# Attention block on eight cores: scaled 16-bit keys and queries, the output product at its body's end, and five late steps' exponentials computed once

### What does this kernel compute?

```python
def ln(x): return (x - mean(x)) / sqrt(var(x) + 1e-5)
def ffn(x):        # w_gate, w_up (384,128), w_down (128,384): int32, times 1/127
    return (silu(x @ wg.T) * (x @ wu.T)) @ wd.T
def attn(z):       # 16 heads of 64; z (2048,128), wq/wk/wv (128,64), fcq/fck/fcv_w (64,1024)
    q, k, v = z @ wq @ fcq_w + fcq_b, z @ wk @ fck_w + fck_b, z @ wv @ fcv_w + fcv_b
    a = softmax(q_h @ k_h.T / 8) for each head h
    return concat_h(a @ v_h) @ fco_w + fco_b
x = x + 0.5 * ffn(ln(x))
x = x + attn(ln(x))
x = x + 0.5 * ffn(ln(x))     # float32 in and out
```

### What does the change do?

KK, K1, K_below, QQ and QL become 16-bit floats instead of 32-bit ones. To keep them in range, keys and queries are multiplied by factors worked out in the kernel: VectorE takes the largest absolute values of the weights ("tallest"), TensorE transposes them, VectorE reduces them ("ranges"), GpSimd works out three factors, TensorE spreads them over the partitions and VectorE inverts two ("scales"). wk is scaled before the key product, TQ by ScalarE as it is copied, and each exponential multiplies its input by the third factor. The shift has two 16-bit parts with a unit of 32768 in K1, and seven stages instead of six. The product with the output weights moves from the middle of its body of four steps to the body's end, on TensorE and on VectorE, except in the last such body. In steps 54, 56, 58, 60 and 62 ScalarE computes only the 32-bit exponential; VectorE rounds it into Ph, and GpSimd and VectorE wait for that before they take the remainder.

```diff
...
+K_RANGE = 512.0
+Q_RANGE = 32768.0
+SHIFT_UNIT = 32768.0
+SMALLEST = 1e-9
...
-    "H0 4", "wvT 0", "T0 2", "H0 5", "D0 0", "H0 6", "H0 7", "T0 3", "H0 8", "fkT 0", "wvS 0", "D0 1", "H0 9",
-    "H0 10", "MH 0", "H0 11", "T1 0", "D0 2", "TQ 0", "V 0", "K 0", "qp 0", "D0 3", "MH 1", "T1 1", *maxima(0, 0, 2),
+    "H0 4", "wvT 0", "T0 2", "H0 5", "D0 0", "H0 6", "H0 7", "T0 3", "H0 8", "ranges 0", "fkT 0", "wvS 0", "D0 1", "H0 9",
+    "H0 10", "MH 0", "H0 11", "scales 0", "T1 0", "D0 2", "TQ 0", "V 0", "K 0", "qp 0", "D0 3", "MH 1", "T1 1", *maxima(0, 0, 2),
...
-    "biases 0", "H0 4", "wvT 0", "T0 2", "H0 5", "D0 0", "H0 6", "H0 7", "ln1 0", "T0 3", "H0 8", "D0 1", "H0 9",
-    "ln1 1", "H0 10", "D0 2", "H0 11", "ln1 2", "qp 0", "V 0", "K 0", "D0 3", "ln1 3", *maxima(0, 0, 3), "K 1",
+    "biases 0", "H0 4", "wvT 0", "T0 2", "H0 5", "D0 0", "tallest 0", "H0 6", "tallest 1", "H0 7", "ln1 0", "T0 3", "H0 8", "ranges 0", "D0 1", "H0 9",
+    "ln1 1", "H0 10", "D0 2", "H0 11", "scales 0", "ln1 2", "qp 0", "V 0", "K 0", "D0 3", "ln1 3", *maxima(0, 0, 3), "K 1",
...
-    "ln0 0", "ln0 1", "ln0 2", "ln0 3", "HP0 3", "HP0 4", "HP0 5", "HP0 6", "ln1 0", "HP0 7", "HP0 8", "ln1 1",
+    "ln0 0", "ln0 1", "ln0 2", "ln0 3", "HP0 3", "HP0 4", "HP0 5", "HP0 6", "ln1 0", "ranges 0", "HP0 7", "HP0 8", "ln1 1",
...
-           "rewarm", "xb", "shift")
+           "rewarm", "xb", "shift", "tallest")
...
+def out_at_end(cycle):
+    return bool(products_due(cycle)) and cycle != LAST_DOUBLE
...
+    if out_at_end(cycle):
+        room = {"fourth scores": len(units) > 8, "fourth product": 2, "remainders": 0}
...
-    return (maxima_behind(cycle, *UNIT_SLOTS[0:6]) + products_due(cycle) + maxima_behind(cycle, *UNIT_SLOTS[6:]))
+    return maxima_behind(cycle, *UNIT_SLOTS) + products_due(cycle)
...
+ROUNDED_LATE = [t for t in SHARED if t % 2 == 0 and t >= 2 * (TAIL_CYCLE + 1)]
...
-        K_below = sb("K_below", [P, SEQ], F32R)
+        K_below = sb("K_below", [P, SEQ], F16)
...
+        tallest = sb("tallest", [P, 4])
+        bounds = sb("bounds", [1, 4])
+        safe_bounds = sb("safe_bounds", [1, 4])
+        query_terms = sb("query_terms", [1, 3])
+        range_row = sb("range_row", [1, 3])
+        scales = sb("scales", [P, 3])
+        wk_scaled = sb("wk_scaled", [P, DK])
...
-        KK = sb("KK", [P, SEQ], F32R)
-        K1 = sb("K1", [P, SEQ], F32R)
+        KK = sb("KK", [P, SEQ], F16)
+        K1 = sb("K1", [P, SEQ], F16)
...
-        QQ = sb("QQ", [P, BLOCKS * QB], F32R)
-        QL = sb("QL", [P, BLOCKS * QB], F32R)
+        QQ = sb("QQ", [P, BLOCKS * QB], F16)
+        QL = sb("QL", [P, BLOCKS * QB], F16)
...
-        shift = sb("shift", [P, TPB, 2])
-        shift_parts = sb("shift_parts", [P, 2, TPB])
+        shift = sb("shift", [P, TPB])
+        shift_rest = sb("shift_rest", [P, TPB, 2])
+        shift_parts = sb("shift_parts", [P, 2, TPB], F16)
+        first_shift = sb("first_shift", [P, 2, TPB])
...
-                    sp.dma_start(K1[0:DK, tokens(i)].bitcast(F32), KK[0:DK, tokens(i)].bitcast(F32)
+                    sp.dma_start(K1[0:DK, tokens(i)], KK[0:DK, tokens(i)]
...
-                    sp.dma_start(K_below[half(1), tokens(i)].bitcast(F32), KK[0:DK, tokens(i)].bitcast(F32)
+                    sp.dma_start(K_below[half(1), tokens(i)], KK[0:DK, tokens(i)]
...
-                        sp.dma_start(QQ[half(1 - a), queries_of(i, a)].bitcast(F32),
-                                     QQ[half(a), queries_of(i, a)].bitcast(F32)).then_inc(queries_written[i], 16)
+                        sp.dma_start(QQ[half(1 - a), queries_of(i, a)],
+                                     QQ[half(a), queries_of(i, a)]).then_inc(queries_written[i], 16)
...
-                        sp.dma_start(QL[DK + part:DK + part + 1, queries_of(g, a)].bitcast(F32),
+                        sp.dma_start(QL[DK + part:DK + part + 1, queries_of(g, a)],
...
-            fill(nc.gpsimd.memset(K1[DK:SCORE_ROWS, :].bitcast(F32), 1.0), 4)
+            fill(nc.gpsimd.memset(K1[DK:SCORE_ROWS, :], SHIFT_UNIT), 4)
...
+            fill(nc.gpsimd.memset(tallest[:, :], 0.0), 8)
...
                 pool.wait_ge(exp_done, t + 1)
+                if t in ROUNDED_LATE:
+                    pool.wait_ge(rounded, ROUNDED_LATE.index(t) + 1)
                 if t >= RING:
...
                     hidden_lo(i)
+                elif what == "ranges":
+                    wait_emptied(pool, "ranges", 0)
+                    link(nc.gpsimd.tensor_scalar(safe_bounds[:, :], bounds[:, :], SMALLEST, None, ALU.max))
+                    nc.gpsimd.tensor_scalar(range_row[:, 0:1], safe_bounds[:, 1:2], EMBED / K_RANGE, None, ALU.mult)
+                    nc.gpsimd.tensor_scalar(query_terms[:, 0:1], safe_bounds[:, 0:1], float(DK * EMBED), 1.0, ALU.mult,
+                                            ALU.add)
+                    link(nc.gpsimd.tensor_tensor(query_terms[:, 1:2], safe_bounds[:, 2:3], safe_bounds[:, 3:4],
+                                                 ALU.mult))
+                    link(nc.gpsimd.tensor_tensor(query_terms[:, 2:3], query_terms[:, 0:1], query_terms[:, 1:2],
+                                                 ALU.mult))
+                    link(nc.gpsimd.tensor_scalar(range_row[:, 1:2], query_terms[:, 2:3], DK ** 0.5 / Q_RANGE, None,
+                                                 ALU.mult))
+                    nc.gpsimd.tensor_tensor(range_row[:, 2:3], range_row[:, 0:1], range_row[:, 1:2], ALU.mult
+                                            ).then_inc(ranges_ready, 1)
                 elif what == "bv_fo":
...
-                    nc.scalar.copy(TQ[0:DK, :].rearrange("k (p u) -> k u p", u=OWN_TILES), take(
-                        act, what, i)[0:DK, 0:OWN].rearrange("k (u p) -> k u p", u=OWN_TILES)).then_inc(free_of(what, i), 1)
+                    act.wait_ge(scales_ready, 1)
+                    nc.scalar.activation(TQ[0:DK, :].rearrange("k (p u) -> k u p", u=OWN_TILES), take(
+                        act, what, i)[0:DK, 0:OWN].rearrange("k (u p) -> k u p", u=OWN_TILES), ACT.Copy,
+                                         scale=scales[0:DK, 1:2]).then_inc(free_of(what, i), 1)
...
                 act.wait_ge(scores_ready, t + 1)
-                if t >= RING:
+                if t >= RING and t not in ROUNDED_LATE:
                     act.wait_ge(product_done, t + 1 - RING)
...
                     wait_emptied(act, "D0", NTB - 1)
-                nc.scalar.activation(Ph[:, t % RING, :].rearrange("p (k q) -> p k q", k=KPS), scores, ACT.Exp)
+                if t not in ROUNDED_LATE:
+                    nc.scalar.activation(Ph[:, t % RING, :].rearrange("p (k q) -> p k q", k=KPS), scores, ACT.Exp, scale=scales[:, 2:3])
                 if t >= 2:
...
-                                             ACT.Exp).then_inc(exp_done, 1)
+                                             ACT.Exp, scale=scales[:, 2:3]).then_inc(exp_done, 1)
...
-                                     ACT.Exp).then_inc(exp_done, 1)
+                                     ACT.Exp, scale=scales[:, 2:3]).then_inc(exp_done, 1)
...
                 elif stage == 2:
-                    done = total(shift[:, :, 0], tops[:, g, :, 1:3])
+                    done = total(shift[:, :], tops[:, g, :, 1:3])
                 elif stage == 3:
-                    done = nc.vector.tensor_reduce(shift[:, :, 1].bitcast(F32R), shift[:, :, 0:1], AXX, ALU.max,
-                                                   negate=True)
+                    if g >= 2:
+                        dve.wait_ge(shift_written, SHIFT_MOVES * (g - 1))
+                    nc.vector.tensor_scalar(shift_rest[:, :, 0], shift[:, :], 1.0 / SHIFT_UNIT, None, ALU.mult)
+                    done = nc.vector.tensor_scalar(shift_parts[:, 0, :], shift[:, :], 1.0 / SHIFT_UNIT, None, ALU.mult)
                 elif stage == 4:
-                    if g >= 2:
-
-                        dve.wait_ge(shift_written, SHIFT_MOVES * (g - 1))
-                    done = nc.vector.tensor_reduce(shift_parts[:, 0, :].bitcast(F32R), shift[:, :, 0:1], AXX, ALU.max)
+                    done = total(shift_rest[:, :, 1], shift_parts[:, 0, :].unsqueeze(2), negate=True)
                 elif stage == 5:
-                    done = total(shift_parts[:, 1, :], shift[:, :, :])
+                    done = total(shift[:, :], shift_rest[:, :, :])
+                elif stage == 6:
+                    done = nc.vector.tensor_copy(shift_parts[:, 1, :], shift[:, :])
                 done.then_inc(shift_ready if stage == SHIFT_STAGES - 1 else shift_chain, 1)
...
+                elif what == "tallest" and i == 0:
+                    dve.wait_ge(const_ready, 8)
+                    dve.wait_ge(watt_in, 16 * 4)
+                    nc.vector.tensor_reduce(tallest[:, 0:2], w_in[:, 0:2, :], AXX, ALU.max, apply_absolute_value=True)
+                    dve.wait_ge(fc_in["fkT"], 16)
```

(87 more changed lines are left out.)

### What did one profiled run look like?

One profiled execution on the slowest core, in us unless ns is written; L12 is line 12 of the kernel. 1 busy time (PEld: TensorE's weight loads), 2 busy tenths in 40 slices (PEclk: granted clock), 3 DMA queues, 4 the chain that ended last, 5 costly groups with the idle time before them and its releaser, 6 DMA issues.

```text
span 233.4 us, 4368 instructions; the slowest of 8 cores (231.4 to 233.4 us)
## 1 busy us (share of the span) xinstructions
PE 223.2 (96%) x1538; PEld 142.3 (61%) x1538; DVE 155.5 (67%) x373; ACT 175.3 (75%) x252; POOL 164.5 (70%) x128
## 2 busy tenths in 40 slices
PE   7899999999999999999999999999999999999972
PEld 7757678677664656557555665655656564545662
DVE  0699786998686577748747865875776575535442
ACT  2489999877895978688497857959777797997320
POOL 6346752817799789897968969888896986776010
PEclk9999999999999999999999999999999999999999
DMA  5870003253100000000000000000000000000000
GB/s 140 208 185 1 1 3 67 55 120 83 40 3 0 0 3 1 1 3 2 1 3 0 1 5 0 1 5 0 0 3 1 0 1 3 1 2 3 0 0 25
DMA packets 15240, 5.67 MB, mean 24 GB/s; under 512 B 9241, under 2 KB 14514, under 8 KB 15218
## 3 DMA queue, kind: packets, MB, share of 16 engines
q1 hardware_dynamic: 14274, 4.79, 10.5%
q10 hardware_dynamic: 944, 0.59, 1.0%
HBM read 3.09 MB, written 0.13 MB: 14 GB/s over the span
## 4 chain that ended last, share of the span: by engine, by line
PE 87%; DVE 4%; DMA 2%; ACT 2%; issue 2%; POOL 1%; POOLq 0%; ACTq 0%; DVEq 0%
PE banks L1233 14%; PE banks L1234 12%; PE banks L1302 12%; PE banks L1278 11%; PE banks L1048 9%; PE banks L1056 5%; PE banks L1041 5%; PE banks L1121 3%; PE banks L1262 3%; PE banks L1020 3%; DMA X<-in_z 2%; PE banks L1145 2%; PE banks L1157 2%; PE banks L1173 1%; PE banks L1200 1%
## 5 line engine op out<-in xcount | busy, mean ns | idle before, releaser
L540 POOL TENSOR_TENSOR Pl<-work,Ph 128x1024 f16<-128x1024 f32 (+1 forms) x63 | 126.3, 2029 | 23.1 <-ACT work L712 22.8
L833 DVE TENSOR_REDUCE pm<-banks 128x1 f32<-128x512 f32 x128 | 84.9, 687 | 38.1 <-PE banks L1056 23.4
L702 ACT ACTIVATE Ph<-banks 128x1024 f16<-128x1024 f32 x64 | 66.3, 1036 | 25.6 <-PE banks L1234 25.4
L712 ACT ACTIVATE work<-banks 128x1024 f32<-128x1024 f32 x63 | 65.6, 1041 | 0.6 <-POOL Pl L540 0.5
L1233 PE MATMUL banks<-QQ,KK 128*128 128x512 f32 x128 | 54.7, 428 | 1.1 <-DVE QL L898 0.5
L1234 PE MATMUL banks<-QL,K 66*128 66x512 f32 x128 | 50.8, 397 | 0.0
L1278 PE MATMUL banks<-Ph,TT 128*128 128x512 f16 x128 | 38.1, 384 | 0.0
L1048 PE MATMUL banks<-KK,QQ 128*128 128x512 f32 x80 | 36.7, 476 | 0.0
L1233 PEld LDWEIGHTS banks<-QQ,KK 128*128 128x128 f32 x128 | 24.2, 189 | 12.8 <-issue 5.4
L1302 PE MATMUL banks<-Pl,TT 128*32 128x512 f16 x256 | 31.0, 381 | 0.0
L1305 PE MATMUL banks<-Pl,ones 128*32 128x512 f16 x128 | 30.9, 381 | 0.0
(11 more groups left out here) (146 smaller groups left out, 309.0 us busy)
## 6 DMA issues: line engine op xcount, KB each, us to landing
X<-in_z SPq DMA_DIRECT2D x4, 256.0 KB, 7.2
QQ<-QQ SPq DMA_DIRECT2D x16, 64.0 KB, 2.0
fo_u<-in_fco_w SPq DMA_DIRECT2D x1, 512.0 KB
K<-KK SPq DMA_DIRECT2D x4, 128.0 KB, 2.3
K_below<-KK SPq DMA_DIRECT2D x4, 128.0 KB, 2.3
QL<-shift_parts SPq DMA_DIRECT2D x28, 1.0 KB, 2.0
moved_sums<-fo_u SPq DMA_DIRECT2D x28, 1.0 KB, 2.0
fq<-in_fcq_w SPq DMA_DIRECT2D x1, 256.0 KB, 4.1
```

What stands on the lines that cost most here:

```text
L540: nc.gpsimd.tensor_tensor(Pl[:, t % RING, part], Pf[:, t % 2, part], Ph[:, t % RING, part], ALU.subtract).then_inc(lo_ready, 1)
L702: nc.scalar.activation(Ph[:, t % RING, :].rearrange("p (k q) -> p k q", k=KPS), scores, ACT.Exp)
L712: nc.scalar.activation(Pf[:, t % 2, :].rearrange("p (k q) -> p k q", k=KPS), scores, ACT.Exp).then_inc(exp_done, 1)
L833: return nc.vector.reduce_max(pm[:, block_ % 2, tile, chunk:chunk + 1], full, AXX)
```

### How long did it take before?

| | before |
|---|---|
| time, median of 3 runs | 234.57 us (234.4 to 235.75) |
| the profiled execution: its own time, its span | 235.57 us, 233.4 us |
| spans of the eight cores | 231.4 to 233.4 us |
| busy: TensorE / ScalarE / GpSimd / VectorE | 223.2 / 175.3 / 164.5 / 155.5 us |
| remainders on GpSimd (L540) | 63, 126.3 us |
| exponentials (L702 and L712) | 127, 131.9 us |
| maxima on VectorE (L833) | 128, 84.9 us |

### What was predicted before the run?

The prediction took TensorE as the limit, busy all 20 us of a 20 us steady-stage window. Its terms summed as 234.6 - 10 - 1 + 1.5 = 225 us, with a range of 220 to 230.5 us.

### What happened to the run time?

New time over old: 1.023, so slower.

The changed kernel takes 240.07 us (median of 4 runs, 240.0 to 240.27) beside 235.06 us before: ratio 1.023, 95% interval 1.0205 to 1.0254, 5 us slower. The forecast was 225 us. The spans of the profiled execution's cores are 235.5 to 238.2 us.

What follows compares the result with a forecast made beforehand.

Steps and rivals of the forecast that it cites:

- 10 us off the steady stage: Steady stage: four steps go from about 10.0 to 9.15 us, counted as 0.8 us for each of 12.5 groups.
- 1 us off the last twelve steps: Last twelve steps, without maxima: 48 score products lose 0.023 us each, 1.1 us; counted as 1 us.
- 1.5 us for the search of the range: Before the steady stage: ranges and scales add some 2.5 us on VectorE, queries wait for scales; 1.5 us lost.
- the score products get 0.02 us shorter each: Steady stage on TensorE: 16 bits take 18 x 0.023 = 0.41 us off the products of four steps.
- a pair of half-height maxima: Steady stage on TensorE: a pair falls from 0.44 us to one place of 0.22 us, another 0.44 us per four steps.
- The output product's move: Product with the output weights: moving it changes only when its time comes, gain nothing.
- The way to a slower kernel that the prediction named: GpSimd's remainders, crowded by VectorE, stretch from 2.1 to over 2.5 us a step and scales delay keys: 237 us.

Runs made afterwards that it cites:

- run 14: Not a run's label: "run 14 times" counts operations in the kernel before with multiply and copy forms in its shift; 255.34 us, ratio 1.086.
- the kernel with a faster ScalarE: The changed kernel with the exponentials' factor as a constant in the instruction instead of read from a tile; 240.3 us, ratio 1.0245.

### Why was the prediction wrong?

The prediction was 225 us; 240.07 us was measured, so the direction was wrong. It had taken 10 us off the steady stage (steps 0 to 52, in blocks of eight), 1 us off the last twelve steps, and had added 1.5 us for the search of the range.

**The main cause of the slower kernel** is a step that the prediction didn't have. Once a block, a short chain on VectorE works out the shift, the maximum that is subtracted from the scores. The 16-bit shift needs multiplications by 1/32768 and a rounding, which the change writes with VectorE's multiply and copy forms, where the kernel before used reductions only. Such an operation of 128x4 elements takes 0.16 us, but with a remainder of GpSimd running (its subtraction of 128x1024 elements, 2.1 us) it waits until that one ends: the first two took 1.41 and 2.16 us at the first shift of the steady stage, just to the ends of GpSimd's operations. TensorE stood 3.9 us behind them, 3.3 us more than with reductions. In this stand or right behind it, by the core, its granted clock fell to the lower of its two levels, 1.2 GHz, so that score products started 0.43 instead of 0.216 us apart, and 5.1 us were lost in four steps. With the same values made by the reduction form, and nothing else changed, the kernel took 234.1 us instead of 240.07: 6.0 us, more than the 5 us by which the change is slower. With the multiply and copy forms put into the shift of the 32-bit kernel, and nothing else changed, that one went from 234.4 to 255.3 us. The prediction has no term for the shift: its new form and its seventh stage stood at nothing, without a reason.

The Trainium skill has this rule on the page "SBUF — State Buffer", section "Who interferes with whom": VectorE's second pair of ports is GpSimd's, copies, casts and tensor_scalar may take it, the later one "fully blocks" until the first has finished, and tensor_reduce never contends on this chip. The traces agree to some hundredths of a us: 77.55 and 79.62 us for the ends of the two multiplications, 77.5 and 79.6 us for the remainders', and 0.16 us for every reduction in its place.

**Ten us off the steady stage (four steps from 10.0 to 9.2 us):** the mechanism was right in part; two sizes were off, one term was missing, and one was put at nothing.

- That the score products get 0.02 us shorter each was right: 16-bit ones start 0.216 us apart, 32-bit ones 0.24. The prediction counted two whole maxima in four steps; the trace of the kernel before has four (and two pairs), which makes 0.05 us a group, 0.6 us in all, in the change's favour.
- That a pair of half-height maxima (two score tiles side by side, each on half of TensorE's rows) falls from 0.44 to 0.22 us was wrong. From the start of the pair to the next product it went from 0.44 to 0.32 us, and with the gap ahead of it from 0.54 to 0.42 us. The 16-bit products on Pl run four side by side in one place, but a pair that splits the rows did not run in one: the loads of weights stood 0.42 us ahead of it and 0.23 us behind it. The Trainium skill's page "TensorEngine Tiling (Array Packing)", section "Key Properties", says that a change of the tiling mode drains TensorE; the 0.42 us fit this, but no run here isolates it.
- The exponentials have no term. Their factor now comes from a tile, and each takes 1.13 instead of 1.04 us, with starts 1.00 instead of 0.90 us apart. With the factor as a constant in the instruction and the shift's reductions the kernel took 231.4 us, 2.7 us less than with the reductions alone. The Trainium skill puts the price of such an operand at about 93 ns ("ScalarE: Activation LUTs", section "What ACT_TABLE_LOAD costs"), and the 0.09 us here agree.
- The output product's move was put at nothing. With it undone (and the late rounding too) steps 0 to 52 took 125.4 to 126.0 us on the eight cores, where they took 124.4 us with it: 1.0 to 1.6 us in the change's favour. The whole kernel took 234.9 us beside 234.1.
- With both hindrances gone, the slow forms and the operand from a tile, steps 0 to 52 take 121.9 us instead of 127.6: 5.7 us of the 10. A block of eight steps fell from 19.9 to 18.9 us, 1.0 us where 1.6 were forecast, and the first two blocks gave 0.3 and 0.7 us. The pairs explain an estimated 0.4 of the 0.6 us that are missing in a block (four of them, each 0.10 us less gain than forecast); what holds the rest, and the first blocks, has not been traced.

**One and a half us for the search of the range** was too little: without this work the kernel took 237.6 us, 2.5 us less. It was priced by VectorE's busy time, but its reductions also stand in front of work that TensorE waits for, and the scales come 0.95 us late once more: from 20 to 40 us TensorE is busy 17.9 us with this work and 20.0 us without.

**One us off the last twelve steps** was nearly right: from step 52 to the last product on Pl it was 27.5 us before and 26.8 us after, 0.7 us. That came of the 16 bits: with the late exponentials computed twice again it was 26.8 us as well. ScalarE finished its steps earlier, and TensorE, busy 9.8 of 10 us there already before, did not.

The account, from 225 to 240 us: 6.0 us for the multiply and copy forms, 2.7 us for the operand of the exponentials, 4.3 us that the steady stage did not give, 1.0 us more for the search of the range, 0.3 us less gained in the last steps. That is 14.3 of 15.1 us. Of the rest 0.5 us is the kernel before, which took 235.06 us beside the changed one and 234.57 us when the forecast was made. The way to a slower kernel that the prediction named had the direction of the crowding the wrong way round: GpSimd's remainders stayed at 2.1 us, and it was VectorE that waited for them.

### What carries over to other kernels?

Where GpSimd works without a pause beside VectorE, count not only how long a small VectorE operation takes but which form it has: a copy, cast or multiply of four elements can cost a whole GpSimd instruction, and a reduction that yields the same value costs 0.16 us. If VectorE's operation stands in a chain that TensorE waits for, the loss is the wait and the lower clock after it; where TensorE doesn't wait for the chain, the same delay costs little. An experiment that removes one hindrance can move another under a running instruction, so a null result (as with the constant factor alone) is read in the trace before it is believed, and tried again with the first cause out of the way.

### What did the runs show that was not expected?

- Two operations of 128x4 elements in another form made a kernel of 234.4 us 21 us slower: run 14 times, they took 23 us more than 0.16 us each. In the changed kernel a wait of 3.25 us at the first shift cost 5.1 us, as the clock fell too, while waits of 1.2 and 1.4 us at the last shift left the time to the last product on Pl at 26.8 us.
- The same wait is a matter of hundredths of a us: the multiplication at 99.16 us in the changed kernel, between two remainders, took 0.17 us, the one at 99.30 us in the kernel with a faster ScalarE, 0.05 us behind the start of a remainder, took 2.09 us.
- Two half-height 16-bit score tiles side by side cost 0.42 us, twice the 0.216 us of a whole one, so that pairing them gained nothing.
